# An expert stage whose gated activations are turned by DMA transposes, with layer two three tiles behind layer one

### What does this kernel compute?

```python
scores = softmax(xf @ Wg.T)                       # 8 experts
expert_weights, expert_indices = top_k(scores, 2) # two experts a token
gates = (one_hot(expert_indices, E) * (expert_weights / expert_weights.sum(-1, keepdims=True))[..., None]).sum(axis=1)
h1 = xf @ W1.T + low-rank + b1                    # 256 -> 512, for each expert
h3 = xf @ W3.T + low-rank + b3
g = silu(h1) * h3
y_e = g @ W2.T + low-rank + b2                    # 512 -> 256
x + sum over e of gates[e] * y_e[e]
```

### What does the change do?

TensorE no longer transposes g. ScalarE casts g itself to 16 bits, VectorE subtracts to get the low half, both halves stand side by side in `g_split` (128 slots x 1,024 columns), and SyncE turns that by one DMA transpose into one of four buffers `g_turned`. Layer two runs three tiles behind layer one, where it ran two behind, and its PSUM bank alternates between two. ScalarE's and VectorE's parts of the stage are written out for all 39 tiles, without a loop; TensorE keeps its loop of four tiles.

```diff
 NB = T // BT
 WARM = 6
 RB = 4
+LAG = 3
 EARLY = TILES - 2 * KB
 NBATCH = 2
 SLOT_TILES = (T * K) // P + E - 1
...
         h3_sb = [part(H) for _ in range(2)]
         silu_sb = [part(H) for _ in range(2)]
         g_sb = [part(H) for _ in range(2)]
-        gT_hi = [part(H // 2, F16) for _ in range(2)]
-        gT_lo = [part(H // 2, F16) for _ in range(2)]
+        g_split = [part(H, F16) for _ in range(2)]
         y_sb = [part(D) for _ in range(2)]
         y_gated = [part(D) for _ in range(2)]
         slot_rows = part(2 * SLOT_TILES, I32).rearrange("p (n i) -> p n i", n=2)
...
         gate = part(K * TILES).rearrange("p (k j) -> p k j", k=K)
         gate_l = part(K * TILES // 2, F16).rearrange("p (k j) -> p k j", k=K)
         gate_h = part(K * TILES // 2, F16).rearrange("p (k j) -> p k j", k=K)
+        at[0] = -(-at[0] // 8) * 8
+        scratch_at = at[0]
         in_tile = part(NC_ * SLOT_TILES // 2, F16).rearrange("p (s n) -> p s n", s=SLOT_TILES)
         tile_val = part(NC_ * 3 * SLOT_TILES // 2, F16).rearrange("p (v s n) -> p v s n", v=3, s=SLOT_TILES)
         gate_v = part(2 * SLOT_TILES).rearrange("p (v s) -> p v s", v=2)
         empty = part(SLOT_TILES)
         main_end = at[0]
+        at[0] = scratch_at
+        g_turned = [part(H, F16) for _ in range(RB)]
+        main_end = max(main_end, at[0])
         assert max(cond_end, main_end) <= REGION, (cond_end, main_end)
 
 
...
         ps_xT, ps_hT, ps_g0, ps_g1, ps_l1, ps_l2, ps_u, ps_lora = bank
         ps_counts, ps_rows, ps_gates = ps_g0, ps_l2, ps_u
         ps_h1, ps_h3 = bank[0:2], bank[2:4]
-        ps_gT, ps_y = bank[6], bank[7]
+        ps_y = bank[6:8]
 
         block = ctx.enter_context(nc.Block())
 
...
 
             rows = (S.rows0, S.rows1, S.rows2, S.rows3)
             turned = (S.turned0, S.turned1, S.turned2, S.turned3)
-            for i in range(SLOT_TILES):
+            g_turned_in = (S.g_turned0, S.g_turned1, S.g_turned2, S.g_turned3)
+
+            def turn_rows(i):
                 v, n = i % RB, i // RB
                 sp.wait_ge(rows[v], 16 * (n + 1))
                 after(sp, S.h3_ps, i + 1 - RB)
                 sp.dma_start_transpose(rowsT[v].rearrange("p (c t) -> p c t", t=P), rows_in[v]).then_inc(turned[v], 16)
+
+            def turn_g(i):
+                sp.wait_ge(S.g_lo, i + 1)
+                after(sp, S.y_ps, i + 1 - RB)
+                sp.dma_start_transpose(g_turned[i % RB].rearrange("p (c t) -> p c t", t=P), g_split[i % 2]
+                                       ).then_inc(g_turned_in[i % RB], 16)
+
+            for i in range(RB):
+                turn_rows(i)
+            for i in range(SLOT_TILES):
+                if i + RB < SLOT_TILES:
+                    turn_rows(i + RB)
+                turn_g(i)
 
             sp.wait_ge(S.added0, 16 * ((SLOT_TILES + 1) // 2))
             sp.wait_ge(S.added1, 16 * (SLOT_TILES // 2))
...
             act.wait_ge(S.gap, 1)
             act.activation(e2, gap, ACT.Exp).then_inc(S.e2, 1)
 
-            def silu_of(i, v):
-                act.wait_ge(S.h1, i[0] + 1)
-                act.activation(silu_sb[v], h1_sb[v], ACT.Silu).then_inc(S.silu, 1)
-
-            def gT_high(i, v):
-                act.wait_ge(S.gT_ps, i[0] + 1)
-                after(act, S.y_ps, i[0] - 1)
-                act.copy(gT_hi[v], ps_gT[:, :]).then_inc(S.gT_hi, 1)
-
-            def gated(i, v):
-                act.wait_ge(S.y, i[0] + 1)
-                if isinstance(i[0], int) and i[0] == 0:
+            def silu_of(i):
+                act.wait_ge(S.h1, i + 1)
+                act.activation(silu_sb[i % 2], h1_sb[i % 2], ACT.Silu).then_inc(S.silu, 1)
+
+            def g_high(i):
+                act.wait_ge(S.g, i + 1)
+                if i >= 2:
+                    act.wait_ge((S.g_turned0, S.g_turned1, S.g_turned2, S.g_turned3)[(i - 2) % RB], 16 * ((i - 2) // RB + 1))
+                act.copy(g_split[i % 2][:, 0:H], g_sb[i % 2]).then_inc(S.g_hi, 1)
+
+            def gated(i):
+                act.wait_ge(S.y, i + 1)
+                if i == 0:
                     act.wait_ge(S.slot_gate, 1)
-                after(act, (S.added0, S.added1)[v], 16 * i[1])
-                act.activation(y_gated[v], y_sb[v], ACT.Copy, scale=slot_gate[:, ds(i[0], 1)]).then_inc(S.y_gated, 1)
-
-            def step(i, h, v, peeled=False):
-
-                n = SLOT_TILES
-                if not peeled or i < n:
-                    silu_of((i, h), v)
-                if not peeled or 1 <= i <= n:
-                    gT_high((i - 1, h - 1 + v), 1 - v)
-                if not peeled or 2 <= i:
-                    gated((i - 2, h - 1), v)
-
-            for i in range(4):
-                step(i, i // 2, i % 2, peeled=True)
-            turns = (SLOT_TILES - 5) // 2
-            with act.Fori(2, 2 + turns) as m:
-                for v in range(2):
-                    step(m * 2 + v, m, v)
-            for i in range(4 + 2 * turns, SLOT_TILES + 2):
-                step(i, i // 2, i % 2, peeled=True)
+                if i >= 2:
+                    act.wait_ge((S.added0, S.added1)[i % 2], 16 * (i // 2))
+                act.activation(y_gated[i % 2], y_sb[i % 2], ACT.Copy, scale=slot_gate[:, i:i + 1]).then_inc(S.y_gated, 1)
+
+            for i in range(SLOT_TILES + LAG):
+                if i < SLOT_TILES:
+                    silu_of(i)
+                    g_high(i)
+                if i >= LAG:
+                    gated(i - LAG)
 
 
         @block.vector
...
                 dve.scalar_tensor_tensor(h3_sb[v], ps_h3[v][:, :], inv, biases[:, ds(at + H, H)], mul, add).then_inc(S.h3, 1)
                 dve.wait_ge(S.h3, i + 1)
                 dve.wait_ge(S.silu, i + 1)
-                after(dve, S.gT_ps, i - 1)
                 dve.tensor_tensor(g_sb[v], h3_sb[v], silu_sb[v], mul).then_inc(S.g, 1)
 
-            def gT_low(i, v):
-                dve.wait_ge(S.gT_hi, i + 1)
-                dve.tensor_tensor(gT_lo[v], ps_gT[:, :], gT_hi[v], sub).then_inc(S.gT_lo, 1)
+            def g_low(i, v):
+                dve.wait_ge(S.g_hi, i + 1)
+                dve.tensor_tensor(g_split[v][:, H:], g_sb[v], g_split[v][:, 0:H], sub).then_inc(S.g_lo, 1)
 
             def y_of(i, v, at):
                 dve.wait_ge(S.y_ps, i + 1)
                 after(dve, S.y_gated, i - 1)
-                dve.scalar_tensor_tensor(y_sb[v], ps_y[:, 0:D], inv, biases[:, ds(at + 2 * H, D)], mul, add).then_inc(S.y, 1)
-
-            def step(i, v, expert, expert2, peeled=False):
-
-                n = SLOT_TILES
-                if not peeled or i < n:
+                dve.scalar_tensor_tensor(y_sb[v], ps_y[v][:, 0:D], inv, biases[:, ds(at + 2 * H, D)], mul, add).then_inc(S.y, 1)
+
+            def step(i, v, expert, expert_y):
+
+                if i < SLOT_TILES:
                     h1_of(i, v, expert * BE)
                     g_of(i, v, expert * BE)
-                if not peeled or 1 <= i <= n:
-                    gT_low(i - 1, 1 - v)
-                if not peeled or 2 <= i:
-                    y_of(i - 2, v, expert2 * BE)
-
-            def pair(i, peeled=False):
+                if i >= LAG:
+                    y_of(i - LAG, 1 - v, expert_y * BE)
+                if i < SLOT_TILES:
+                    g_low(i, v)
+
+            dve.wait_ge(S.tile_expert, 1)
+            dve.wait_ge(S.biases_in, 32)
+            for i in range(0, SLOT_TILES + LAG, 2):
                 e = experts_of(mybir.EngineType.DVE, i, 2)
                 for v in range(2):
-                    if not peeled or i + v < SLOT_TILES + 2:
-                        step(i + v, v, e[2 + v], e[v], peeled)
-
-            dve.wait_ge(S.tile_expert, 1)
-            dve.wait_ge(S.biases_in, 32)
-            pair(0, peeled=True)
-            pair(2, peeled=True)
-            turns = (SLOT_TILES - 5) // 2
-            with dve.Fori(2, 2 + turns) as m:
-                pair(m * 2)
-            for i in range(4 + 2 * turns, SLOT_TILES + 2, 2):
-                pair(i, peeled=True)
+                    step(i + v, v, e[LAG + v], e[v])
 
 
         @block.tensor
...
                                          w_[:, ds(at + (w + c * H), H)], start=(n == 0), stop=(n == len(passes) - 1))
                     last.then_inc(done, 1)
 
-            def g_T(i, v):
-                pe.wait_ge(S.g, i + 1)
-                after(pe, S.gT_lo, i)
-                for n in range(HC):
-                    last = pe.transpose(ps_gT[:, n * P:(n + 1) * P], g_sb[v][:, n * P:(n + 1) * P], ident[:, :])
-                last.then_inc(S.gT_ps, 1)
-
-            def second_layer(i, v, at):
-                pe.wait_ge(S.gT_lo, i + 1)
-                after(pe, S.y, i)
-                passes = [(g_, c, w_) for c in range(HC) for g_, w_ in ((gT_hi, w_hi), (gT_hi, w_lo), (gT_lo, w_hi))]
-                for n, (g_, c, w_) in enumerate(passes):
-                    last = pe.matmul(ps_y[:, 0:D], g_[v][:, c * P:(c + 1) * P], w_[:, ds(at + (2 * DC * H + c * D), D)],
```

(38 more changed lines are left out.)

### Where does the old version spend its time?

How to read it: one execution, slowest core, us unless ns; L and a number is a source line. 1 busy time by engine, 2 the same in 40 slices (tenths; PEclk the granted TensorE clock), 3 DMA queues, 4 the chain that set the end, 5 groups by cost and what they waited for, 6 DMA issues and landing times.

```text
span 410.0 us, 7228 instructions
## 1 busy us (share of the span) xinstructions
PE 333.3 (81%) x1854; PEld 222.3 (54%) x1855; DVE 288.4 (70%) x653; ACT 129.2 (32%) x235; POOL 228.0 (56%) x232
## 2 busy tenths in 40 slices
PE   0257775979979798998337999999999999999980
PEld 0235453756656565766224566666666666666650
DVE  2798764889879687788983676676676676676650
ACT  1420221414323332343310234333333433333430
POOL 5086363666857565655505056675765666665542
PEclk9977967898989778999556899999999999999996
DMA  7983699561635334379205234455455455455432
GB/s 197 384 297 108 183 349 397 191 191 66 195 110 175 100 114 124 123 218 379 118 0 96 60 53 91 78 99 92 77 92 100 78 87 105 77 88 95 74 40 26
DMA packets 43533, 56.65 MB, mean 138 GB/s; under 512 B 24218, under 2 KB 36266, under 8 KB 42730
## 3 DMA queue, kind: packets, MB, share of 16 engines
q1 hardware_dynamic: 34076, 40.16, 32.7%
q0 software_dynamic: 8768, 14.42, 18.8%
q10 hardware_dynamic: 672, 1.87, 1.4%
HBM read 42.13 MB, written 12.12 MB: 132 GB/s over the span
## 4 chain that ended last, share of the span: by engine, by line
PE 48%; DVE 18%; issue 15%; DMA 10%; POOL 3%; POOLq 2%; DVEq 1%; ACTq 0%; ACT 0%
PE bank L1392 20%; PE bank L1408 9%; PE bank L1228 5%; PE bank L1240 3%; PE bank L1400 3%; DMA region<-lora_d 3%; DMA w_lo<-in_shiftZ 3%; DVE region L704 2%; DMA region<-in_path_tab,region 2%; DVE region L712 2%; PE bank L1222 2%; PE bank L1256 2%; PE bank L1206 2%; POOLq L515 2%; POOL region L509 2%
## 5 line engine op out<-in xcount | busy, mean ns | idle before, releaser
L1392 PE MATMUL bank<-w_hi,region 128*128 x312 | 100.7, 385 | 3.6 <-DMA region<-region 2.1
L528 POOL DMA_INDIRECT out_rows<-region x39 | 61.8, 1585 | 64.2 <-ACT region L659 57.3
L425 POOL TENSOR_TENSOR w_lo<-region,w_hi 128x512 f16<-128x512 f32 (+1 forms) x48 | 56.6, 1185 | 20.4 <-ACT w_hi L572 19.7
L509 POOL DMA_INDIRECT region<-u_rows,region x39 | 46.8, 1201 | 27.2 <-issue 24.3
L1392 PE MATMUL bank<-w_lo,region 128*128 x156 | 60.1, 385 | 0.0
L1408 PE MATMUL bank<-w_hi,region 128*128 x312 | 57.5, 273 | 0.8 <-DVE region L1145 0.8
L572 ACT CAST w_hi<-region 128x512 f32 (+1 forms) x48 | 29.7, 619 | 86.9 <-DVE region L811 86.7
L1127 DVE SCALAR_TENSOR_TENSOR region<-bank,region 128x512 f32<-128x512 f32 x39 | 27.0, 692 | 37.3 <-PE bank L1392 36.3
L1392 PEld LDWEIGHTS bank<-w_hi,region 128*128 128x128 f16 x312 | 30.9, 99 | 39.3 <-issue 8.2
L1228 PE MATMUL bank<-region 128*128 128x256 f32 x192 | 52.1, 411 | 0.0
L811 DVE SCALAR_TENSOR_TENSOR region<-region,bank 128x512 f32<-128x512 f32 x48 | 32.5, 677 | 21.6 <-PE bank L1206 10.8
(11 more groups left out here) (172 smaller groups left out, 527.9 us busy)
## 6 DMA issues: line engine op xcount, KB each, us to landing
region<-in_W1T SPq DMA_DIRECT2D x8, 512.0 KB, 3.6
region<-in_W3T SPq DMA_DIRECT2D x8, 512.0 KB, 4.1
region<-in_W2T SPq DMA_DIRECT2D x8, 512.0 KB
region<-in_biases SPq DMA_DIRECT2D x1, 3840.0 KB, 13.8
u_rows<-region SPq DMA_DIRECT2D x8, 256.0 KB, 4.2
region<-in_xT SPq DMA_DIRECT2D x1, 1536.0 KB, 15.3
region<-in_x SPq DMA_DIRECT2D x1, 1280.0 KB, 11.0
region<-in_biases SPq DMA_DIRECT2D x1, 1280.0 KB, 9.0
```

The source lines that it names most:

```text
L425: pool.tensor_tensor(w_lo[:, ds(e * WE + h * HALF, HALF)], w_full[h % 3], w_hi[:, ds(e * WE + h * HALF, HALF)], ALU.subtract).then_inc(S.w ...
L509: pool.indirect_dma_start(rows_in[i % RB], None, u_rows, bass.IndirectOffsetOnAxis(ap=slot_rows[:, 0, i:i + 1], axis=0)).then_inc((S.rows0 ...
L528: pool.indirect_dma_start(out, bass.IndirectOffsetOnAxis(ap=slot_rows[:, 1, i:i + 1], axis=0), y_gated[i % 2], None, compute_op=ALU.add).t ...
L1392: last = pe.matmul(bank_[:, :], rowsT[q][:, (part_ + c) * P:(part_ + c + 1) * P], w_[:, ds(at + (w + c * H), H)], start=(n == 0), stop=(n ...
```

### What were the times without the change?

| what | value |
|---|---|
| median of 3 runs | 412.75 us (406.06 to 416.85) |
| profiled execution, its own time | 411.69 us |
| span of its profile | 410.0 us |
| TensorE busy | 333.3 us, 81% |
| VectorE busy | 288.4 us, 70% |
| ScalarE busy | 129.2 us, 32% |
| GpSimd busy | 228.0 us, 56% |
| the chain that ended last | TensorE 48%, VectorE 18%, issue 15%, DMA 10% |

### What happened to the run time?

Change in run time: +52.3%.

The changed kernel took 622.54 us (median of four runs, 617.69 to 627.58) against 409.77 us for the kernel before (median of four). The ratio is 1.523, with a 95% interval of 1.511 to 1.534. The forecast was 403 us.

A forecast was written before the change was run, and what follows sets the result against it. The prediction took TensorE to bound the expert stage, 4.34 us a tile before and 3.90 us after. Sum: 412.75 - 17 (transposes) + 5 (last tile) + 2.5 (stalls) = 403 us, range 394 to 417 us.

The forecast's parts named there:

- three tiles of lead, nearly 12 us: Expert stage, layer one to layer two: this lead should cover the latency of the DMA transpose of g.
- 2.5 us for the stalls of the whole stage: Expert stage: allowance of 2.5 us added to the forecast for stalls despite the lead.
- VectorE's idle 0.9 us a tile: Expert stage: VectorE's new wait for ScalarE's cast, mostly covered by y's 0.41 us eviction, fits the idle 0.9 us.
- The DMA estimate: Expert stage: 3.6 us of DMA in a 3.90 us tile, 1.4 us of it for transposing g; full but fits.
- The strongest way to the other side: Expert stage: DMA engines over nine tenths busy deliver g late; about 4.4 us a tile, 422 us; slower: chance 0.16.
- The saving of 17 us: Expert stage: four transposes off TensorE save 0.44 us in each of 39 tiles, if 3.90 us of TensorE remains longest.
- The tail: End of the stage: nothing covers the last tile's cast, low part and transpose landing; about 5 us more.

### Why was the prediction wrong?

**The main cause.** The changed kernel is 213 us slower because the fixed orders of ScalarE, SyncE and GpSimd close into a ring of waits that lets one tile through every 10.5 us, where TensorE's work is 3.9 us. The cast of g on ScalarE waits for the transpose of g two tiles back, as g's 16-bit halves have two buffers; SyncE sends that transpose after one of rows; GpSimd gathers those rows only after an add; and that add waits for a gating of y that ScalarE's list puts behind the cast of the tile before. In the trace the six stretches of one turn sum to 10.51 us, and the adds follow each other every 10.72 us. With the edge moved by one tile at one link alone, the kernel went from 622.5 us to 472.0 us (SyncE's two transposes in the other order) or to 468.8 us (GpSimd gathering six tiles ahead instead of five); with both, to 417.0 us. No work was taken away in any of them.

**The step that failed** is the sentence that three tiles of lead, nearly 12 us, should cover the latency of the transpose. I counted the lead on TensorE alone, from the end of layer one to layer two three tiles later, and took for granted that the transpose starts when the low half of g is made. It starts when SyncE's list reaches it, and a transpose of rows stands in front, for which SyncE waited 145.8 us in 200 us of the profile. All four links can be read in the program, three of them in the diff and the fourth, GpSimd's lead of five tiles, in the part that did not change. I priced each wait against its own engine's idle time and never followed one round from a tile back to the same place on a later tile. The sum had 2.5 us for the stalls of the whole stage; measured, a tile took 6.3 us longer than before (10.72 against 4.42 us). The Trainium skill, in "PSUM — Partial Sum Buffer", section "Engine vs sequencer instructions", says that the queues of ScalarE, VectorE and GpSimd are strict first-in-first-out. The trace agrees: a y evicted at 401.45 us was gated at 409.20 us, behind a cast that had waited 8.35 us.

**VectorE's idle 0.9 us a tile** was to hold its new wait for the cast. Without the ring it can: with SyncE's order turned and GpSimd one tile further ahead, a stretch of tiles ran at 3.90 us with a wait of 0.35 us for the cast in each. In the changed kernel the cast itself waited 7.9 us a tile for its buffer, and VectorE waited 228.6 us for it over 31 tiles. The forecast asked how long the cast takes, not what it waits for.

**The DMA estimate** of 3.6 us a tile was right (3.7 us by the queues' shares), and the DMA engines are not what made the changed kernel slow: their queues took 34.8% of the time in it. The strongest way to the other side, that transposes of g come late because those engines are over nine tenths busy, named the right wait for the changed kernel and the wrong reason. The kernel before with 35 such transposes added, which nothing waits for, took 415.0 us against 410.5 us: 1.2% for the load itself. Whether the load would still fit at 3.90 us a tile, as the forecast had it, is not shown. With the ring stretched over three tiles (SyncE's order turned, GpSimd one tile further ahead) the kernel took 417.0 us at 4.58 us a tile, near the 422 us at 4.4 us of that way, though TensorE itself waited only 0.8 us for transposed g from 260 to 380 us.

**The saving of 17 us** from the transposes off TensorE is real in its term: 3.90 us a tile appear where nothing else binds. But it did not show in the total. The kernel with the ring stretched, at 417.0 us (408.5 to 418.6), missed the 403 us forecast, and its median did not come below the 410.5 us of the kernel before; TensorE was busy 88.6 us in 100. What takes the rest is not settled. The DMA engines were 87% busy in that kernel, and the cast still waited for transposes (19.6 us in nine waits from 260 to 380 us), which both a fuller DMA and the remaining three-tile ring would bring; much of the chain of waits also runs through GpSimd and the landing of its adds. One number points to the DMA load without showing it: the kernel before with the extra transposes, also at 87%, took 4.59 us a tile, the same pace with 0.44 us more of TensorE's work. A kernel with more buffers for g and rows, which would test the ring's part, was not tried.

**The tail** was over-priced: from the last product of layer one to the start of the last add it took 8.1 us before and 10.3 us in the kernel with the ring stretched, 2.2 us more where 5 us were forecast.

**What was not the cause.** Written-out ScalarE and VectorE are in all of the changed kernel's variants, the one at 417.0 us included. TensorE's granted clock fell to 0.74 from 300 to 340 us, where the kernel before held 1.00 from 245 to 385 us. The lower clock came with the waits: in the variant at 417.0 us it was 1.00, the 2.4 GHz level, from 300 to 400 us.

### What carries over to other kernels?

When a change puts a DMA or a buffer wait into a software pipeline, follow one round: from an instruction, through what it waits for and through whatever stands ahead of that in the same queue, until the same instruction of another tile is reached. The length of the round divided by the number of tiles that it steps back is a floor for the period, whatever the engines' busy time says; here 10.5 us over one tile. If it exceeds the busiest engine's time, move one link by a tile (an order, a gather's lead or, not tried here, a buffer), and follow the round again, since a new order can close another one. With ScalarE gating y before its cast, and nothing else changed, the kernel still took 523.8 us: a round through VectorE's list took 15.45 us over two tiles.

### What did the runs show of the hardware?

A DMA transpose of 1,024 columns held SyncE for 1.26 us, hardly more than the 1.19 us of one of 512 columns. What doubled was the DMA engines' time: 0.69 us of all 16 engines for 512 columns before the change (16.4% of 80 us over 19), and in the changed kernel 2.13 us for one of each kind (19.2% of 200 us over 18 pairs), which leaves about 1.4 us for 1,024 columns.

TensorE's same products ran at both levels of its clock, 2.4 and 1.2 GHz, within one tile of the changed kernel. After a wait of 2.60 us it began layer two at 408.84 us with 0.28 us for a product, took 0.42 us for the last one at 410.76 us and 0.63 us for a product of layer one at 411.40 us, and was back at 0.39 us for one at 412.68 us. Over the kernel the products of layer one with the high weights took 465 ns instead of 385 ns on average, 123.9 us instead of 100.7 us of busy time; TensorE is no link of the ring, which hid them.
